# Two attention stages re-cut: 256 and 512 queries a chunk in one, one key block a batch in the other

## The edit

Differential attention cuts the 2304 queries of a head into chunks of 256, 512, 512, 512 and 512 instead of six of 384. The number of max pairs stays (108 a head, each 128 queries against 2 x 384 keys), and a chunk's batches take width / 128 of them: two at 256, four at 512, one after each score from the second on. There are four buffers for the negated maxima instead of one. The hardware loops of both stages are written out, with waits on constants.

Causal attention keeps chunks of 384, but a batch is now a key block of three tiles; both softmax heads of a max unit share one reduction; on the diagonal only the columns that are not masked are computed (384, 256 and 128 of them) and the mask is one 128x128 triangle; rows and sums go through the scores' ring; out, sums and running sums have two buffers each; GpSimd adds the diagonal's tiles only where they are computed.

```diff
 def differential_attention(...):
+    WIDE = 512
+    WIDTHS = (256, WIDE, WIDE, WIDE, WIDE)
+    PER_HEAD = len(WIDTHS)
+    CHUNKS = HEADS * PER_HEAD
...
+    LEAD = 2 * THIRDS * (WIDE // P) + 2 * (WIDE // P)
+    FIRST_PAIRS = 2 * THIRDS * (WIDTHS[0] // P)
+    pair_from = [LEAD]
+    for e in range(TOTAL):
+        pair_from.append(min(pair_from[-1] + span(e // BATCHES)[1] // P, len(pairs)))
...
-                def scores_and_pairs(score_of, pair_of):
-                    for k in range(BATCH):
-                        for j in range(2):
-                            score_of(k, j)
-                        pair_of(k)
+                def scores_and_pairs(e, us):
+                    us = list(us)
+                    if e + 1 < TOTAL:
+                        for i in range(2 * BATCH):
+                            score(BATCH * (e + 1) + i // 2, i % 2)
+                            if i > 0 and us:
+                                max_pair(us.pop(0))
+                    for u in us:
+                        max_pair(u)
...
-                with pe.Fori(0, HEADS // 2) as i:
-                    for m in range(2 * NC):
...
+                for e in range(TOTAL):
+                    q, b = divmod(e, BATCHES)
+                    scores_and_pairs(e, range(pair_from[e], pair_from[e + 1]))
+                    if b == ROWS_AT and q + 1 < CHUNKS:
+                        rows(q + 1)
+                    pv_batch(e)
+                    if b == SUMS_AT and q > 0:
+                        sums(q - 1)
 def causal_attention(...):
-    PBUF = 6
+    BATCH = SUB
+    PBUF = 3 * BATCH
+    NEGS = 4
+    LEAD = NC + 2
...
+    def place(tile):
+        e, i = divmod(tile, BATCH)
+        z, k = batches[e]
+        diagonal = k == z % NC
+        return z, BATCH * k + i, diagonal, i * P if diagonal else 0
...
+                    pe.matmul(bank[:, lo:T], ka[turn % 2][j][:, keys], qa[j][:, queries], start=True, stop=False)
+                    mm = pe.matmul(bank[:, lo:T], kb[turn % 2][j][:, keys], qb[j][:, queries], start=False,
+                                   stop=not diagonal)
+                    if diagonal:
+                        mm = pe.matmul(bank[:, lo:lo + P], ident_bf[:], mask_k[:], start=False, stop=True)
...
+                for u in range(BATCH * LEAD):
+                    max_pair(u)
...
+                    for i in range(BATCH):
+                        if e + 1 < TOTAL:
+                            for j in range(2):
+                                score(BATCH * (e + 1) + i, j)
+                        if i < len(us):
+                            max_pair(us[i])
+                    if e in rows_at:
+                        rows(rows_at[e])
+                    if e >= 0:
+                        pv_batch(e)
+                    if e in ends_at:
+                        sums(ends_at[e])
```

More of the change, by code:

```diff
@@ L262, in differential_attention, with span, queries @@
     add_after = {1: 1, 3: 2, 5: 3}
[L264 to L282, removed]
+    TOTAL = CHUNKS * BATCHES
+    def span(q):
+        c = q % PER_HEAD
+        return sum(WIDTHS[:c]), WIDTHS[c]
+    def queries(q):
+        x, w = span(q)
+        return slice(x, x + w)
+    pairs = [(q, j, s, h) for q in range(CHUNKS) for j in range(2) for s in range(span(q)[1] // P)
+             for h in range(THIRDS)]
+    LEAD = 2 * THIRDS * (WIDE // P) + 2 * (WIDE // P)
[3 more added lines that the diff above has]
+        pair_from.append(min(pair_from[-1] + span(e // BATCHES)[1] // P, len(pairs)))
+    slot = {}
+    for j in range(2):
+        slot["row", 0, j] = len(slot)
+    for e in range(-1, TOTAL):
+        if e + 1 < TOTAL:
+            for i in range(BATCH):
+                for j in range(2):
+                    slot["score", BATCH * (e + 1) + i, j] = len(slot)
+        q, b = divmod(e, BATCHES)
+        if b == ROWS_AT and 0 <= q < CHUNKS - 1:
+            for j in range(2):
+                slot["row", q + 1, j] = len(slot)
+        if b == SUMS_AT and q > 0:
+            slot["sum", q - 1] = len(slot)
+    slot["sum", CHUNKS - 1] = len(slot)
     with ExitStack() as ctx:
@@ L401, in max_pair, with free, score @@
-                def max_pair(par, q, c, u):
-                    j, s, h = u // (SUB * NC // 2), u // (NC // 2) % SUB, u % (NC // 2)
-                    pe.wait_ge(s_red, q * PAIRS + u + 1)
+                def free(at):
+                    if at >= BANKS:
+                        pe.wait_ge(s_taken, at - BANKS + 1)
+                    return ring[at % BANKS]
+                def score(tile, j):
+                    q, g = divmod(tile, STEPS)
+                    par = q // PER_HEAD % 2
+                    if g == 0 and j == 0:
+                        pe.wait_ge(s_taken, slot["row", q, 1] + 1)
+                    bank = free(slot["score", tile, j])
+                    pe.matmul(bank[:, 0:span(q)[1]], ks[par][j][:, g * P:(g + 1) * P], qs[par][j][:, queries(q)],
+                              start=True, stop=True).then_inc(s_ring, 1)
@@ L415, in rows @@
                     for j in range(2):
[L416 to L421, removed]
+                        bank = free(slot["row", q, j])
@@ L422, in rows, with pv_batch @@
+                        for s in range(span(q)[1] // P):
+                            mm = pe.matmul(bank[:, s * P:(s + 1) * P],
+                                           neg_max[q % NEGS][:, j, s:s + 1].broadcast_to([P, P]), ident_r[:],
                                            start=True, stop=True)
                         mm.then_inc(s_ring, 1)
[L425 to L432, removed]
+                def pv_batch(e):
+                    q, b = divmod(e, BATCHES)
+                    n, w = q // PER_HEAD, span(q)[1]
+                    if b == 0:
+                        if q % PER_HEAD == 0:
+                            pe.wait_ge(s_vs, n + 1)
+                        if q > 0:
+                            pe.wait_ge(s_oev, q)
+                    for tile in range(BATCH * e, BATCH * e + BATCH):
+                        g = tile % STEPS
+                        pe.wait_ge(s_taken, slot["score", tile, 1] + 1)
@@ L486, in _ @@
-                sums(CHUNKS - 1, SLOTS * CHUNKS + LEAD, (LEAD + 1) % BANKS)
+                def scores_and_pairs(e, us):
[7 more added lines that the diff above has]
+                        max_pair(u)
+                for u in range(FIRST_PAIRS):
+                    max_pair(u)
@@ new lines, in _ @@
+                rows(0)
+                scores_and_pairs(-1, range(FIRST_PAIRS, LEAD))
+                for e in range(TOTAL):
+                    q, b = divmod(e, BATCHES)
+                    scores_and_pairs(e, range(pair_from[e], pair_from[e + 1]))
+                    if b == ROWS_AT and q + 1 < CHUNKS:
+                        rows(q + 1)
+                    pv_batch(e)
+                    if b == SUMS_AT and q > 0:
+                        sums(q - 1)
+                sums(CHUNKS - 1)
@@ L488, in _, with exps @@
             @block.scalar
             def _(act):
-                act.sem_inc(s_taken, BANKS)
-                act.sem_inc(s_oev, 1)
-                def exps(q, batch):
-                    act.wait_ge(s_pv, q * BATCHES + batch + 1)
-                    for g in range(batch * BATCH, (batch + 1) * BATCH):
-                        back = (g - PBUF) % STEPS
-                        lap = 1 if g >= PBUF else 0
+                def exps(tile):
+                    q, g = divmod(tile, STEPS)
+                    w = span(q)[1]
+                    if tile >= PBUF:
+                        bq, back = divmod(tile - PBUF, STEPS)
+                        act.wait_ge(s_pv, (tile - PBUF) // BATCH + 1)
@@ L531, in _ @@
[L531 to L543 removed]
+                place_rows(0)
@@ L544, in _ @@
+                for e in range(-1, TOTAL):
+                    q, b = divmod(e, BATCHES)
+                    if e + 1 < TOTAL:
+                        for i in range(BATCH):
+                            exps(BATCH * (e + 1) + i)
+                    if b == ROWS_AT and 0 <= q < CHUNKS - 1:
+                        place_rows(q + 1)
+                    if b == SUMS_AT and q > 0:
+                        take_sums(q - 1)
+                    if b == BATCHES - 1 and q >= 0:
                         take_out(q)
-                take_sums(CHUNKS - 1, SLOTS * CHUNKS + LEAD, (LEAD + 1) % BANKS)
+                take_sums(CHUNKS - 1)
@@ new lines, in max_pair, with negate @@
+                def max_pair(u):
+                    q, j, s, h = pairs[u]
+                    dve.wait_ge(s_mx, u + 1)
+                    dve.tensor_reduce(maxes[q % 2][:, j, s:s + 1, h], max_ps[u % 2][:, :, 0:T], AX.XY, ALU.max
+                                      ).then_inc(s_red, 1)
+                    if u + 1 == len(pairs) or pairs[u + 1][0] > q:
+                        negate(q, u)
+                def negate(q, u):
+                    if q >= NEGS:
+                        dve.wait_ge(s_ring, slot["row", q - NEGS, 1] + 1)
```

(201 more changed lines are left out.)

633 lines of the change are left out of this document (223 added, 410 removed).

## The program it belongs to

```python
# layer 0, differential attention, 8 heads, hd = 32, values 64 wide
attn1 = softmax(Q1 @ K1.T * hd**-0.5)
attn2 = softmax(Q2 @ K2.T * hd**-0.5)
out = (attn1 - lam * attn2) @ V
...
# layer 1, causal attention, 4 heads of 64
logits = jnp.einsum('bqhd,bkhd->bhqk', q, k) * scale
causal = jnp.tril(jnp.ones((T, T), dtype=bool))
logits = jnp.where(causal, logits, jnp.finfo(logits.dtype).min)
attn_out = jnp.einsum('bhqk,bkhd->bqhd', softmax(logits), v)
```

## The kernel as it stood

| | |
|---|---|
| median time | 5614.09 us |
| the profiled execution's own time / its span | 5616.61 / 5614.9 us |
| PE, DVE, ACT, POOL busy | 93%, 62%, 42%, 55% |
| 1000 to 2000 us (differential attention): PE, DVE, ACT, POOL busy | 994.15, 746.16, 545.10, 909.33 us |
| granted TensorE clock, 1000 to 2000 us | 0.99 |
| causal exponentials, first to last start | 3567.3 to 4277.4 us |
| instructions in the profile | 83831 |

### One profiled run, no edit

The page is one execution under the profiler, slowest core; times in us unless marked ns, Lnnn a source line. Parts: engine busy times, 40 slices in busy tenths (PEclk is TensorE's granted clock), DMA queues, the critical chain, the costliest instruction groups (busy, mean ns, idle before and its releaser), DMA issues. The chain is left out here.

```text
span 5614.9 us, 83831 instructions
## 1 busy us (share of the span) xinstructions
PE 5223.9 (93%) x23692; PEld 3075.5 (55%) x23692; DVE 3487.5 (62%) x4368; ACT 2375.6 (42%) x5273; POOL 3064.7 (55%) x1603
## 2 busy tenths in 40 slices
PE   8799999999999999999999698799997998888799
PEld 4455555555555555555555344455654555555355
DVE  3477777777777777777776355554553445445384
ACT  3255555555555555555555222233332333333332
POOL 0089899998998999989999400355553000000000
PEclk9799999999999999999999788899998999999899
DMA  5611111111111111111111355421222000000101
GB/s 218 197 44 39 32 31 44 45 36 30 37 45 40 31 39 39 43 40 32 31 44 45 90 158 161 123 63 31 55 63 71 6 23 20 19 22 11 47 9 51
DMA packets 239461, 309.81 MB, mean 55 GB/s; under 512 B 86976, under 2 KB 221386, under 8 KB 231122
## 3 DMA queue, kind: packets, MB, share of 16 engines
q1 hardware_dynamic: 239060, 304.85, 19.7%
HBM read 190.69 MB, written 114.08 MB: 54 GB/s over the span
## 5 line engine op out<-in xcount | busy, mean ns | idle before, releaser
L658 POOL TENSOR_TENSOR diff_run_pool<-diff_run_pool,diff_probs 128x768 f32<-128x768 f32 x1152 | 2246.5, 1950 | 112.7 <-ACT diff_probs L506 23.9
L586 DVE TENSOR_REDUCE diff_maxes<-diff_max 128x1 f32<-128x768 f32 x1752 | 1571.1, 951 | 700.3 <-PE diff_max L408 699.4
L506 ACT ACTIVATE diff_probs<-diff_ring 128x384 f32<-128x384 f32 x3462 | 1398.0, 495 | 865.6 <-PE diff_ring L398 831.6
L434 PE MATMUL diff_out_ps<-diff_probs,diff_vs 128*64 128x384 f32 x6912 | 1251.8, 498 | 0.0
L398 PE MATMUL diff_ring<-diff_qs,diff_ks 97*128 97x384 f32 x3462 | 1075.1, 385 | 17.4 <-issue 10.1
L408 PE MATMUL diff_max<-diff_ks,diff_qs 96*128 96x384 f32 x3504 | 948.0, 352 | 40.8 <-DMA diff_vs<-v_rows 32.2
L398 PEld LDWEIGHTS diff_ring<-diff_qs,diff_ks 97*128 97x128 f32 x3462 | 606.1, 188 | 546.0 <-issue 356.1
L434 PEld LDWEIGHTS diff_out_ps<-diff_probs,diff_vs 128*64 128x64 f32 x6912 | 447.5, 137 | 545.4 <-issue 342.1
L408 PEld LDWEIGHTS diff_max<-diff_ks,diff_qs 96*128 96x128 f32 x3504 | 609.4, 192 | 87.0 <-issue 33.0
L2051 POOL MEMSET ffn_before<- 128x128 f32 x1 | 0.2, 205 | 987.8 <-POOLq L63 987.8
L1307 DVE TENSOR_REDUCE causal_maxes<-causal_max 128x1 f32<-128x384 f32 x522 | 281.1, 552 | 317.1 <-PE causal_max L1185 191.7
(11 more groups left out here) (228 smaller groups left out, 6028.8 us busy)
## 6 DMA issues: line engine op xcount, KB each, us to landing
diff_qs<-qk_hi SPq DMA_DIRECT2D x68, 288.0 KB, 4.4
diff_ks<-qk_hi SPq DMA_DIRECT2D x68, 288.0 KB, 6.1
diff_recip<-row_factors SPq DMA_DIRECT2D x194, 96.0 KB, 2.8
o_rows<-diff_normed SPq DMA_DIRECT2D x97, 192.0 KB, 1.8
qk_hi<-proj_hi SPq DMA_DIRECT2D x12, 1536.0 KB, 5.8
qk_lo<-proj_lo SPq DMA_DIRECT2D x12, 1536.0 KB, 9.6
causal_qa<-qk_hi SPq DMA_DIRECT2D x120, 96.0 KB, 2.5
diff_qs<-qk_lo SPq DMA_DIRECT2D x34, 288.0 KB, 5.3
```

Of the source, the lines that this page charges most:

```text
L434: mm = pe.matmul(out_ps[VD * j:VD * (j + 1), 0:T], vs[par][:, g, j, :], probs[g % PBUF][:, j * T:(j + 1) * T], start=g == 0, stop=g == STE ...
L506: act.activation(probs[g % PBUF][:, j * T:(j + 1) * T], ring[bank][:, 0:T], ACT.Exp, scale=SCALE).then_inc(s_taken, 1)
L586: dve.tensor_reduce(maxes[side][:, row:row + 1, h], max_ps[u % 2][:, :, 0:T], AX.XY, ALU.max).then_inc(s_red, 1)
L658: pool.tensor_tensor(run_pool[:], acc[:], probs[g % PBUF][:], ALU.add).then_inc(s_accp, 1)
```

## Timing with the edit

Faster: a run takes 0.73% less time than it did.

The changed kernel takes 5569.11 us (median of 4 runs, 5566.33 to 5571.47) against 5611.66 us for the kernel before beside it: ratio 0.9927, 95% interval 0.991 to 0.9944, 43 us faster. It was forecast at 5575 us.

What follows compares the result with a forecast made beforehand. TensorE was taken to set the pace in both stages, GpSimd just below in the differential one. From 5614 us, +64 differential and -95 causal, less a little for loop registers, gave 5575 us, range 5445 to 5675.

Steps and rivals of the forecast that it cites:

- two large terms: Whole kernel: differential stage +64 us in 16 heads from the re-cut chunks, causal stage about -95 us.
- Four max pairs share two buffers; the third and fourth wait for VectorE.: Differential wide batch: third and fourth pairs wait for first and second reductions; phase 3.7 us, period 6.4 instead of 5.7.
- A 512-column matmul takes 0.227 us.: Differential value matmuls: 0.227 us at 512 columns against 0.174 at 384; twelve a batch take 2.72 us.
- GpSimd stays just below.: Differential stage: GpSimd's 14 additions a chunk, about 37 us, stay just below TensorE's 40.5 us for 512 queries.
- The forecast's way to a slower kernel: VectorE's wider additions delay maxima another us per chunk, causal gain only half: 5680 us; chance of slower overall 0.25.
- The loops' registers are worth a few us at most.: Both stages' hardware loops written out: removing their register instructions saves a few us at most.
- The causal term: Causal attention, TensorE leading: diagonal cut 46 and 23 us, handovers 39, prologue giving back about 15; about -95 us.
- The cut of the diagonal: Causal diagonal: a third less streaming on 864 matmuls saves 46 us, narrow masks about 23 us.
- Fewer handovers to and from the value matmuls: Causal attention on TensorE: 84 instead of 252 handovers, 0.23 us each, save 39 us.
- A longer prologue gives back about 15 us: Causal attention: a longer prologue costs about 15 us of the stage's savings.

## Looking back

### Why the prediction was right

The forecast was 5575 us and 5569 us was measured. Its two large terms had the right sign; both were too small, +64 where the traces have +94 and -95 where they have -144, and the errors nearly cancelled. The direction was reasoned; that the time came within 6 us of the forecast is luck.

**The cause of the outcome.** The re-cut causal stage makes the kernel 143 us faster: put alone into the kernel before, it gave 5462.65 against 5605.36 us. The chunks of 256 and 512 in the differential stage make it about 106 us slower: the changed kernel with six chunks of 384 and its pairs after every second score took 5463.07 us instead of 5569.11. That leaves 37 us; the rest of the measured 43 is within what the kernel before itself differs by between the two sets of runs (5611.66 and 5605.36 us).

**"Four max pairs share two buffers; the third and fourth wait for VectorE."** Right, and it is why the wider matmuls brought a loss. The forecast put the batch at 6.4 us, the chunk of 512 at 40.5 and the head at 182; the trace has 6.50, 40.74 (sums to sums, 1507.32 to 1548.06) and 184 (2946 / 16). With the third pair moved behind the sixth score and the fourth behind the values, and VectorE's addition put before its fourth reduction, the kernel took 5468.38 us: 101 us came back with no matmul removed. Which of the two changes of order gave how much was not run. The term was mis-sized, +64 forecast against +94 in the trace. The forecast had the fourth pair start 3.0 us into the phase of scores and maxima, and it does (1514.79 to 1517.78); what follows it takes 0.79 us instead of 0.7, because a pair after a wait takes 0.46 us instead of 0.35. By head the shortfall is 2.1 us. The four wide chunks have 1.0 of it (40.74 us each against 40.5). The chunk of 256, put at about 20 us, has the rest: 184.1 less four wide chunks is 21.2. Beside that chunk the trace has batches with four pairs but scores of only 256 columns, where the third pair stood idle for 0.46 us (at 1570.82) instead of 0.23; no run isolates this part. The wait repeats with nearly the same length in every wide batch shown (0.22 to 0.24 us idle). The Trainium skill says of this pattern (Perfetto Trace Analysis, Optimization Strategy) that the same gap repeating on the engine that should be saturated can mean that there isn't enough SBUF or PSUM for the next tile. The trace has such a gap, with 129.4 us of weight loads waiting for the reductions in 1000 us where the kernel before had 6.7, and the wait is for one of the two PSUM buffers of the pairs; but the 101 us came back with the same two buffers, by order alone. More buffers weren't tried: three banks of ring, four of pairs and one of output are in use, and by the Trainium skill (PSUM — Partial Sum Buffer, Specifications (TRN2)) a partition has 8 banks, which no run here shows.

**"A 512-column matmul takes 0.227 us."** Right: twelve value records take 2.72 us, as forecast, against 2.09 at 384 columns, 1.30 times the time for 1.33 times the columns. In the values that saves 0.07 us of 2.79. The forecast had the whole batch without a wait at 5.7 us, against 6.2 for the same columns before; 6.50 less the 0.79 of waiting is 5.71, so the saving of 0.5 us is there, and the wait costs more than it. Moving the pairs reached 6.1, as part of the wait went over to the second pair.

**"GpSimd stays just below."** Right: its row-sum addition waits 2.6 to 3.6 us for VectorE in the three chunks read from the changed kernel's trace, and 40.74 less 3.58 is the forecast 37. With the pairs moved it has only 1.6 to 1.9 us left in a chunk of 38.8, so it comes next. The forecast's way to a slower kernel, VectorE late after its wider additions, was not met: between 1500 and 1560 us VectorE still waited 0.7 to 3.0 us for the first pair of each batch.

**"The loops' registers are worth a few us at most."** Right: six written-out chunks of 384 took 5463.07 us, with the looped stage 5462.65. TensorE's queue had 211 register instructions written out and 5787 looped; the difference cost nothing that could be measured. The forecast took some 8 us off for them (5614 + 64 - 95 is 5583, and it said 5575), which no run shows.

**The causal term, -95 us forecast, -143 measured (-144 from start to end of the stage in the traces).** Its parts:

- The cut of the diagonal was forecast at 69 us (46 of streaming, 23 of masks). With the diagonal computed whole the kernel took 5629.72 us, so it is 61.
- Fewer handovers to and from the value matmuls were forecast at 39 us. With the values issued tile by tile, 252 runs of them instead of 84, the kernel took 5623.99 us, so it is 55, or 0.33 us each (55 / 168) where 0.23 was reckoned. The trace of that kernel has it: 0.09 us more before the values, 0.10 more behind them, and 0.15 inside, since three runs of four records take 3 x 0.80 us and one of twelve 2.09. That is 0.34 us.
- "A longer prologue gives back about 15 us" was the step that failed. The prologue is longer by 15 us (35.3 against 20.0 from the first max matmul to the first value matmul), but it is filled with work that is not done again later: 54 single units of maxima stand in it where the kernel before had done 22. TensorE stood idle for 2.2 us in it and for 2.0 in the shorter one. So it moved work to the front and cost next to nothing; this is read from the two traces, and no run isolates it.
- 61 + 55 = 116 of the 143 us are shown by runs. The other 27 were not isolated. The traces have some parts of it: 18 max units of chunks behind the last are no longer computed (522 to 504, 0.35 us each, 6 us), and the row matmuls fell from 312 records to 144, 25 to 18 us from start to start. The sums fell by another 4. The joint reductions are a candidate for more: causal max weight loads waited 86.2 us for VectorE before and 5.8 after. But a weight load that waits need not hold up a matmul: those max matmuls stood idle for VectorE's reductions for only 2.2 us before and 0.5 after.

### What to carry to other kernels

Before making a tile wider, lay the producer's order beside the consumer's pace: if n producers share k buffers, number k + 1 can't start before the first is consumed. Three pairs, each after two scores, just fitted 0.95 us reductions; four, each after one, did not, and the order alone, on TensorE and VectorE together, was worth 101 us. A producer moved behind a long run of other work waits there for free. When two stages change at once, time each alone: a change of 43 us was a gain of 143 and a loss of about 100. Two errors of 30 to 50 us in the terms of this forecast can't be seen in its total, only in the runs of the parts. And work moved to a prologue need be no cost where the later steps no longer do it and the engine that sets the pace stays busy.

### What the runs showed of the hardware that was not expected

Changing between value matmuls (64 output columns) and score or max matmuls (128) costs TensorE time even when nothing waits: 0.34 us from start to start for each further run that the same values are split into, and 55 us for 168 such runs. A matmul pair that follows a wait took 0.46 us instead of 0.35, with its first weight load starting together with its matmul and not 0.23 us ahead. It is not particular to waits: behind the values, where no wait shows, the first two scores of a wide batch take 0.57 us, where one that follows a pair of maxima takes 0.23, and there too load and matmul start together (both 1514.79). Removing 5576 register instructions from the queue (5787 to 211) changed nothing that could be measured.
